# Flamingo block on one core: projection, norm, expert-weight folding and the first router merged into one straight-line stage

## The diff under test

In attention, the first item's loads are issued at once: the rows that no constant shares go out without a wait, the rest after three fills; GpSimd fills the other two key buffers. The second item's loads wait until the first item's have landed. The residual x is loaded into an on-chip buffer (XR) during attention, and attention's output rows are stored a batch at a time in one layout, so that a batch is one load later.

The mix stage becomes straight-line code of ten slots. Slot s holds for batch s the transposes of attention's rows (A), one expert's weight product (F) and bias product (FB), for batch s-1 the projection, statistics (O) and normalisation into XR (X), and for batch s-2 the transposes and router logits (T, G). The first half's selection (RO) lies in the seventh slot, its positions (RP) and scatter (SC) from the eighth on. The expert stage no longer loads the rows, routes or prepares; its shared experts run beside the second half's selection and scatter.

```diff
-                    for h in range(2):
-                        for r in range(3):
+                    for r in range(3):
+                        if r == 2 and n == 0:
+                            sp.wait_ge(s_cst, 3)
+                        elif r == 2 and n < NU:
+                            sp.wait_ge(s_one, 2 * n + 2)
+                        for h in range(2):
                             rows = slice(64 * h + r * D, 64 * h + (r + 1) * D)
                             sp.dma_start(K[u][rows, :, 0:NK].bitcast(F32),
                                          KS[KPART[r]].rearrange("(i p h d) c -> i h d p c", i=NI, p=2, h=2)[n, h]
                             for kind in range(2):
                                 q = QS[QPART[r]].rearrange("(i p h d) (k c) -> i h k d p c", i=NI, p=2, h=2, k=2)
                                 sp.dma_start(Q[u][rows, kind].bitcast(F32), q[n, h, kind]).then_inc(s_ld[u], 16)
+                    for h in range(2):
                         sp.dma_start(Q[u][64 * h + KROWS:64 * h + 64, :, :, :].bitcast(F32), zero[:, :, :, :]).then_inc(s_ld[u], 16)
...
-                    sp.dma_start(YS[n], ysum[n % 2][:, :, :]).then_inc(s_yst[n % 2], 16)
-
-                sp.wait_ge(s_cst, 2 * NU + 1)
-                for n in range(2):
-                    load(n)
-                    load_values(n)
+                    sp.dma_start(YS[n // NG, :, :, n % NG * GC:(n % NG + 1) * GC], ysum[n % 2][:, :, :]).then_inc(s_yst[n % 2], 16)
+
+                load(0)
+                load_values(0)
+                sp.wait_ge(s_ld[0], 16 * LOADS)
+                load(1)
+                load_values(1)
...
+                    if n % NG == 1:
+                        b = n // NG
+                        sp.dma_start(XR[:, b * QT:(b + 1) * QT, :], a["x"][b].rearrange("(t p) c -> p t c", p=P)
+                                     ).then_inc(s_xr, 16)
...
-                    pool.memset(V[u][:, :, :, D:2 * D], 1.0)
+                    pool.memset(V[u][:, :, :, D:2 * D], 1.0).then_inc(s_one, 1)
+
+                def ones(n):
+                    for h in range(2):
+                        pool.wait_ge(s_one, 2 * n + h)
+                        pool.memset(K[n][64 * h + 32:64 * h + 64, :, :].bitcast(F32), 1.0).then_inc(s_one, 1)
+                    pool.wait_ge(s_one, 2 * n + 2)
...
+                ones(1)
                 values(0)
+                pool.wait_ge(s_v, 1)
+                ones(2)
...
                 dve.memset(zero[:, :, :, :], 0.0).then_inc(s_cst, 1)
-                for u in range(NU):
-                    for h in range(2):
-                        dve.memset(K[u][64 * h + 32:64 * h + 64, :, :].bitcast(F32), 1.0).then_inc(s_cst, 1)
+                for h in range(2):
+                    dve.memset(K[0][64 * h + 32:64 * h + 64, :, :].bitcast(F32), 1.0).then_inc(s_cst, 1)
...
-                pe.wait_ge(s_cst, 2 * NU + 1)
...
+def stage_mix(nc, a, YS, X1S, XS, XR, w, BR, SEL, R, tg, idf):
...
+        events = []
+        for s in range(B + 2):
+            ev = [("A", s), ("F", s)] if s < B else []
+            ev += [("O", s - 1)] if 0 <= s - 1 < B else []
+            ev += [("T", s - 2, 0)] if 0 <= s - 2 < B else []
+            ev += [("FB", s)] if s < B else []
+            ev += [("T", s - 2, 1), ("G", s - 2)] if 0 <= s - 2 < B else []
+            ev += [("X", s - 1)] if 0 <= s - 1 < B else []
+            ev += [("BC",)] if s == B else []
+            steps = []
+            if s == R.HB + 2:
+                steps = [("RO", 0, i) for i in range(R.NRO)]
+                steps.insert(16, ("RT", 0))
+            elif s == R.HB + 3:
+                steps = R.place(0)
+            share = -(-len(steps) // len(ev))
+            for e in ev:
+                events.append(e)
+                events += steps[:share]
+                steps = steps[share:]
+
         with nc.Block() as block:
 
...
+                def load_y(b):
+                    if b >= 2:
+                        sp.wait_ge(s_T, b - 1)
+                    sp.dma_start(y[b % 2][:, :, :], YS[b]).then_inc(s_y[b % 2], 16)
+
+                def load_weights(e):
+                    if e >= 2:
+                        sp.wait_ge(s_bo, e - 1)
+                        sp.wait_ge(s_fL, e - 1)
+                    for dst, src in ((upT, "WupT"), (wg, "Wg"), (up, "Wup"), (wd, "Wd")):
+                        sp.dma_start(dst[e % 2][:, :, :], a[src][e].rearrange("(k p) n -> p k n", p=P)).then_inc(s_f[e % 2], 16)
+
+                load_y(0)
                 sp.dma_start(wraw[:, :, :], a["Wp"].rearrange("(k p) n -> p k n", p=P)).then_inc(s_w, 16)
-                for t in range(QT):
-                    sp.dma_start(bp[:, t], a["bp"].rearrange("(o c) -> o c", o=1).to_broadcast([P, C])).then_inc(s_w, 16)
-
-                def load(b, u, h):
-                    sp.wait_ge(s_T, KC * before(b, 2) + 1)
-                    for g in range(NG):
-                        sp.dma_start(y[u][:, :, g * GC:(g + 1) * GC],
-                                     YS[bass.ds(NG * b + g, 1)].rearrange("o p t c -> (o p) t c")).then_inc(s_ly[u], 16)
-                    sp.wait_ge(s_lx[u], 16 * h + 1)
-                    sp.dma_start(x[:, bass.ds(b, 1)].rearrange("p o (t c) -> p (o t) c", t=QT),
-                                 a["x"][bass.ds(b, 1)].rearrange("o (t p) c -> p (o t) c", p=P)).then_inc(s_lx[u], 16)
-
-                for b in range(NU):
-                    load(b, b, 0)
-                with sp.Fori(1, B // 2) as h:
-                    for u in range(NU):
-                        load(2 * h + u, u, h)
-                fold["sync"](sp)
+                sp.dma_start(bp[:, :], a["bp"].rearrange("(o c) -> o c", o=1).to_broadcast([P, C])).then_inc(s_w, 16)
...
+                for s in range(B + 1):
+                    if s + 2 < B:
+                        load_y(s + 2)
+                    if s >= 1:
+                        sp.wait_ge(s_x1, 2 * s)
+                        sp.dma_start(X1S[s - 1], x1[(s - 1) % 2][:, :, :]).then_inc(s_so[(s - 1) % 2], 16)
+                    if s + 2 < B:
+                        load_weights(s + 2)
+                for u in range(2):
+                    sp.wait_ge(s_so[u], 16 * (B // 2))
...
+            @block.vector
+            def _(dve):
+                dve.wait_ge(s_wH, 1)
+                dve.tensor_tensor(wL[:, :, :], wraw[:, :, :], wH[:, :, :].bitcast(F32), ALU.subtract).then_inc(s_wL, 1)
+                for e in events:
+                    if e[0] == "A":
+                        b = e[1]
+                        for c in range(KC):
+                            dve.wait_ge(s_yH, KC * b + c + 1)
+                            dve.tensor_tensor(yL[b % 2][:, c, :], tp[:, c, :], yH[b % 2][:, c, :].bitcast(F32), ALU.subtract
+                                              ).then_inc(s_yL, 1)
...
+                    elif e[0] == "O":
+                        b = e[1]
+                        dve.wait_ge(s_xb, b + 1)
+                        if b >= 2:
+                            dve.wait_ge(s_so[b % 2], 16 * (b // 2))
+                            dve.wait_ge(s_xf, QT * (b - 1))
+                        for i in range(2):
+                            dve.wait_ge(s_op, 2 * b + i + 1)
+                            dve.scalar_tensor_tensor(x1[b % 2][:, 2 * i:2 * i + 2, :], op[:, 2 * i:2 * i + 2, :], tg[:, 0:1],
+                                                     XR[:, QT * b + 2 * i:QT * b + 2 * i + 2, :], ALU.mult, ALU.add
+                                                     ).then_inc(s_x1, 1)
+                        for i in range(2):
+                            dve.wait_ge(s_x1, 2 * b + i + 1)
+                            for t in (2 * i, 2 * i + 1):
+                                dve.bn_stats(st6[b % 2][:, t, :], x1[b % 2][:, t, :]).then_inc(s_st, 1)
+                        dve.wait_ge(s_st, QT * (b + 1))
+                        r_.carrier(dve)
+                        for t in range(QT):
+                            dve.bn_aggr(st2[b % 2][:, t, :], st6[b % 2][:, t, :]).then_inc(s_ag, 1)
+                        dve.wait_ge(s_ag, QT * (b + 1))
+                        dve.tensor_scalar(var[b % 2][:, :], st2[b % 2][:, :, 1], LN_EPS, None, ALU.add).then_inc(s_var, 1)
...
-                        dve.wait_ge(s_rs, b + 2)
-                        for t in range(QT):
-                            dve.tensor_scalar(xf[u][:, t, :], x1[u][:, t, :], st2[u][:, t, 0:1], rstd[u][:, t:t + 1],
-                                              ALU.subtract, ALU.mult).then_inc(s_xf, 1)
-
-                run(dve, "CAB", do)
-                fold["vector"](dve)
+                            act.activation(XR[:, QT * b + t, :], x1[b % 2][:, t, :], ACT.Identity, bias=nmr[b % 2][:, t:t + 1],
+                                           scale=rstd[b % 2][:, t:t + 1]).then_inc(s_xf, 1)
...
+                    elif e[0] == "T":
+                        b, c = e[1], e[2]
+                        n = KC * b + c
```

(226 more changed lines are left out.)

534 lines of the change are left out of this document (252 added, 282 removed).

## The program it belongs to

```python
# y = causal self-attention + cross-attention to 1601 context rows, 16 heads of 16
x = x + tanh(g_xattn[0]) * (attention(layernorm(x), ctx_512) @ Wp + bp)

xf = layernorm(x).reshape(-1, 256)
for j in range(2):                       # two layers, the same experts
    gate = xf @ router_W[j] + router_b[j]
    ids = top_k(gate + gate_bias[j], 2)  # 2 of 6 experts for each token
    weights = softmax(gate over ids)
    h = xf @ exp_Wup + exp_bup
    h = silu(h @ exp_Wg + exp_bg) * h
    combined = sum of weights * (h @ exp_Wdown + exp_bdown)
    s = (xf @ share_Wup + share_bup), 2 shared experts of the same form
    y = xf + combined + share_out
    xf = y * rsqrt(mean(y * y) + EPS) * norm_w[j]
x = x + tanh(g_ffn[0]) * xf
```

## Baseline

| | |
|---|---|
| median of 3 | 2921.48 us |
| profiled execution | 2920.09 us, span 2918.3 us |
| mean granted TensorE clock | 0.921 of full speed |
| busy share PE, DVE, ACT, POOL | 86%, 67%, 54%, 16% |
| DMA | 314.45 MB, mean 108 GB/s |

### Its profile

One profiled execution on the slowest core, in us unless ns is written; L12 is line 12 of the kernel. 1 busy time (PEld: TensorE's weight loads), 2 busy tenths in 40 slices (PEclk: granted clock), 3 DMA queues, 4 the chain that ended last, 5 costly groups with the idle time before them and its releaser, 6 DMA issues. The chain is left out here.

```text
span 2918.3 us, 55549 instructions
## 1 busy us (share of the span) xinstructions
PE 2508.1 (86%) x20166; PEld 1525.0 (52%) x20166; DVE 1965.5 (67%) x3218; ACT 1564.7 (54%) x3316; POOL 452.5 (16%) x534
## 2 busy tenths in 40 slices
PE   6881799999999999999999996667759979988896
PEld 5781344444444444444444443556648867766675
DVE  6774788888888888888888882733423634544546
ACT  3440277777777777777777775122224422432442
POOL 0000000100101001010010101202141340430413
PEclk9996699999999999999999998767879989998998
DMA  6995846647566475564755613631123321320533
GB/s 225 397 380 145 114 69 95 84 73 102 67 86 84 73 98 71 83 85 74 96 73 80 87 26 101 203 127 38 49 102 100 114 89 35 121 85 29 155 102 94
DMA packets 171153, 314.45 MB, mean 108 GB/s; under 512 B 46296, under 2 KB 117503, under 8 KB 162559
## 3 DMA queue, kind: packets, MB, share of 16 engines
q1 hardware_dynamic: 156318, 269.19, 44.8%
q0 software_dynamic: 12288, 33.57, 3.6%
q10 hardware_dynamic: 2304, 8.39, 0.8%
HBM read 169.72 MB, written 131.87 MB: 103 GB/s over the span
## 5 line engine op out<-in xcount | busy, mean ns | idle before, releaser
L664 ACT ACTIVATE at_P<-at_ST 128x512 f32<-128x512 f32 (+4 forms) x2176 | 1095.8, 559 | 433.5 <-PE at_ST L707 411.8
L618 DVE TENSOR_REDUCE at_part<-at_R 128x2 f32<-128x804 f32 x1024 | 975.8, 993 | 142.3 <-PE at_R L695 130.5
L722 PE MATMUL at_OP<-at_P,at_V 128*32 128x256 f32 x8192 | 642.3, 385 | 16.1 <-ACT at_O L672 12.9
L707 PE MATMUL at_ST<-at_Q,at_K 64*128 64x512 f32 (+4 forms) x2176 | 523.0, 455 | 5.5 <-ACT at_P L664 5.5
L695 PE MATMUL at_R<-at_K,at_Q 64*128 64x402 f32 x2048 | 421.4, 401 | 81.6 <-DMA at_Q<-at_zero 67.6
L707 PEld LDWEIGHTS at_ST<-at_Q,at_K 64*128 64x128 f32 (+1 forms) x2176 | 215.5, 181 | 332.3 <-ACT at_P L664 312.5
L695 PEld LDWEIGHTS at_R<-at_K,at_Q 64*128 64x128 f32 x2048 | 198.1, 188 | 257.5 <-issue 170.4
L722 PEld LDWEIGHTS at_OP<-at_P,at_V 128*32 128x32 f32 x8192 | 163.3, 108 | 263.6 <-ACT at_P L664 181.5
L596 POOL TENSOR_SCALAR_AFFINE_SELECT at_P<-at_P 128x512 f32<-128x512 f32 x128 | 81.5, 637 | 1095.7 <-ACT at_P L664 1095.7
L615 DVE TENSOR_REDUCE at_mx<-at_R 128x2 f32<-128x256 f32 (+3 forms) x256 | 209.7, 821 | 42.9 <-PE at_R L688 40.8
L1544 DVE TENSOR_TENSOR ex_ab<-ex_bank,ex_sg 128x256 f32<-128x256 f32 x148 | 62.8, 424 | 253.5 <-ACT ex_sg L1635 171.3
(11 more groups left out here) (218 smaller groups left out, 3908.9 us busy)
## 6 DMA issues: line engine op xcount, KB each, us to landing
at_K<-k_parts SPq DMA_DIRECT2D x192, 264.1 KB, 10.6
k_parts<-pj_kpart SPq DMA_DIRECT2D x32, 800.5 KB, 8.3
at_Q<-q_parts SPq DMA_DIRECT2D x384, 64.0 KB, 10.9
ex_xb<-sorted SPq DMA_DIRECT2D x148, 128.0 KB
expert_rows<-ex_rb SPq DMA_DIRECT2D x148, 128.0 KB
v_items<-pj_vbuf SPq DMA_DIRECT2D x32, 544.0 KB, 6.5
at_vraw<-v_items SPq DMA_DIRECT2D x32, 544.0 KB, 17.1
q_parts<-pj_qpart SPq DMA_DIRECT2D x32, 512.0 KB, 9.3
```

Of the source, the lines that this page charges most:

```text
L618: dve.tensor_reduce(part[:, :, p, q, c], buf[:, :, 0:XC], AX.X, ALU.max).then_inc(s_drain, 1)
L664: act.activation(Pt[(NKT * n + s) % NP][0:rows, h, c0:T], ST[(NST * n + s * G + h) % NB][0:rows, c0:T], ACT.Exp, scale=SCALE).then_inc(s_e ...
L707: pe.matmul(ST[t % NB][0:rows, c0:T], K[n % NU][half, p, keys], Q[n % NU][half, kind, p, c0:T], start=True, stop=True).then_inc(s_st, 1)
L722: ins = pe.matmul(OP[32 * h:32 * h + 2 * D, at], V[n % 2][0:rows, key_tile(s), h, :], Pt[(NKT * n + s) % NP][0:rows, h, at], start=s in (0 ...
```

## Expected

No engine was full before and each phase waited on its own chain; TensorE should bind the slotted stage. Savings of 30 (start), 25 (merged stage) and 30 us (first scatter) sum to 85, giving 2836 us, range 2790 to 2880.

## Timing with the edit

The edit saved 2.9% of the run time.

The changed kernel takes 2839.47 us (median of 8, 2829.22 to 2843.22) against 2923.43 us for the kernel before (median of 8, 2913.33 to 2930.93). The ratio is 0.971, 95% interval 0.969 to 0.9729: 84 us, or 2.9%, faster. The profiled execution took 2838.08 us, its span is 2836.1 us, and the mean granted clock is 0.932 of full speed, after 0.921.

What follows compares the result with a forecast made beforehand.

Steps and rivals of the forecast that it cites:

- The start, 30 us: Before attention: last loads of item 0 wait only for the second key fill, so attention starts about 30 us earlier.
- The merged stage, 25 us with the first scatter in it: Projection, weight folding and first routing, 212 us in series, take about 185 us in one slotted stage, saving some 25.
- TensorE was to bind: In the one slotted stage, TensorE's 129 us of work sets the time.
- Start, end, hand-over and small steps: In the slotted stage: about 15 us of start, end and hand-over, some 10 for bias rows and selection.
- One scatter's cost taken off the later stages, 30 us: First scatter leaves the shared experts, saving about 30 us there; the second stays beside them.
- Its 30 us: In the slotted stage: some 30 us for the first scatter that now falls into it.
- The way to a slower kernel: Unrolled, strictly ordered slots cost the chain and scatters stall it in full: 100 us more, 2936 us; slower 0.04.
- the clock rise in the slots: In the slotted stage, a denser TensorE would leave the 0.52 to 0.72 clock and save more.

## Afterwards

### Why the prediction was right

The forecast was 2836 us, 85 us less; measured were 2839.5 us, 84 us less. The main cause is twofold, and each half was shown by undoing it: attention starts 30 us earlier, and three phases that ran one after another share their idle time. With the old start alone put back the kernel took 2872.5 us, 33 us more. With the three phases put one after another in the same straight-line code it took 2885.6 us, 42 us more than the same kernel with slots (2843.3 us; in both the first scatter has no other GpSimd work behind it). About 14 of these 42 us are that run's own slower routing; against the phases of the kernel before, the slots shorten the stage from 195.5 to 163.1 us, before the scatter that now falls into it adds 25. That the sum came within 4 us is partly luck: the merged stage saved 10 us less than forecast, and the later stages some 8 us more.

- **The start, 30 us: right.** It was read as pure path, since nothing computed before the first attention matmul. That matmul moved from 299.9 to 269.6 us, and attention took 1488.1 us before and 1489.0 us after, so nothing was given back later.
- **The merged stage, 25 us with the first scatter in it: right way, too large.** From attention's last product to the first shared gate the kernel took 211.4 us before and 196.4 us after, so 15 us were saved. Three terms were mis-sized. TensorE was to bind, with 129 us of work: with a quarter of the scatter, where nothing waits for it, the stage takes 163.1 us and TensorE's 610 matmuls, as many as before, are 116 us of it. Start, end, hand-over and small steps were put at 25 us: TensorE idles 47 us, 28 of them in waits for low parts that VectorE makes, and the change-over from attention takes 8 more, 171 us in all where 155 were forecast. The scatter cost 25 us of the stage, not 30 (163.1 us in place of 188.2 with a quarter of its transfers). Eight of the 15 us come from a point that the forecast did not name: the first transpose follows attention's last product after 8.2 us, not 15.9. A batch is now one load of 512 KB, issued first, and the transpose starts 4.2 us behind it; before, it was four loads behind five of weights and bias, and the transpose started 8.7 us behind the first of the four.
- **One scatter's cost taken off the later stages, 30 us: near in size, in another place.** The forecast took it off the shared experts and had the second scatter stay beside them. But in the kernel before the second scatter ran beside the first expert blocks, and the change moved it to the shared experts. They took 96.1 us before and 95.1 after, since the second scatter moved in where the first moved out. What fell is the stretch of the first 13 expert blocks, from 67.5 to 33.9 us. That this came near the forecast's 30 us is luck. Scatters cost 25 to 34 us in each of the three places: 25 in the merged stage, 28 beside the shared experts (96.8 us with the whole first scatter, 68.6 with a quarter), 34 beside the expert blocks. So moving them is worth only the difference of these prices: with both scatters and the second half's selection put back the kernel took 2853.2 us, 14 us more, a difference that only just clears the noise, if at all (ratios 0.969 to 0.9729 and 0.9727 to 0.9782 of the kernel before).
- **How the first scatter holds up the merged stage was not forecast.** Its 30 us were carried over from waits of the kernel before that ended on no engine of the core. In the merged stage it is GpSimd's order: the 32 transfers take it 41 us to issue, and the last batch's reciprocal root, 1 us of work, stands 28 us behind them, and with it all other engines (VectorE waits 25.9 us for it). With the scatter issued behind that root the wait came back in full as the wait of all engines at the stage's end, 25.5 us, and the time stayed (2843.3 us). The Trainium skill, page Perfetto Trace Analysis, section "DMA Instruction — SWDGE (GPSIMD)", says that the profiled end of such a transfer is the moment when the last of GpSimd's two descriptor-writing cores has written its last descriptor, not when the data have moved. The trace agrees: one issue follows another every 1.27 us, the next GpSimd operation starts as the last one ends, at 1930.7 us, and the scatter's packets still move until 1931.8 us.
- **The way to a slower kernel, slots bound by their chain and stalled by scatters in full, did not come to 100 us.** It shows in TensorE's 47 us of waits and in the scatter's 25. Nor did the clock rise in the slots: the granted clock was 0.71, 0.72 and 0.52 in the three phases before, and 0.73 in the steady slots, a mix of 1.2 and 2.4 GHz.

What stays open: beside the shared experts and the expert blocks, engines stood still for up to 20 us during a scatter although the engines they wait for were done. No run tells what held them.

### What to carry to other kernels

Phases that each wait on their own chain are worth putting into one slotted stage when no engine is full: here three phases took 195.5 us one after another, with TensorE busy 129, and 163 us in slots; with a scatter among them the slots took 188. Long issues on an engine that, like GpSimd here, works in order belong where nothing short stands behind them, and the end of a stage counts as something behind them. When a transfer of fixed cost is moved, price it at the new place too: three places here charged 25, 28 and 34 us, and moving two scatters earned about 14 us.

### What the runs showed of the hardware

- An indirect transfer of 128 rows of 1 KB holds GpSimd for 1.27 us, issue to issue; 32 of them take 41 us at about 100 GB/s, with the DMA engines 28 to 30% busy.
- During such a scatter, beside the shared experts, VectorE waited 20.4 us for an instruction whose inputs were ready 14 us before it started.
- GpSimd filled 32x4228 floats nearly as fast as VectorE: two fills took it 7.29 us, and one took VectorE 3.58 us.
